# Six 256 KB weight loads over five iterations in place of two of 768 KB, and eight small VectorE operations moved from the last pair to the head

### What does this kernel compute?

```python
mod = (_silu(L0_c) @ L0_wmod).reshape(L0_c.shape[0], 6, 1, -1)
sa, ca, ga, sb, cb, gb = (mod[:, i] for i in range(6))
ga = (2 * (ga >= 0) - 1) * jnp.maximum(jnp.abs(ga), 0.25)
gb = (2 * (gb >= 0) - 1) * jnp.maximum(jnp.abs(gb), 0.25)
h = _layernorm(x, axis=-1) * (1 + ca) + sa
x = x + ga * attention(h, Wq, Wk, Wv, Wo, rel_emb)
h = _layernorm(x, axis=-1) * (1 + cb) + sb
x = x + gb * ffn(h, gate_w, w1, b1, w2, b2, sw1, sb1, sw2, sb2)
```

### What does the change do?

The six blocks of the FFN weights (512 columns, 256 KB each) are sent one by one in the order in which they are split, each with a semaphore of its own. They go behind the spreads of iterations 1, 2, 3 (two of them), 4 and 5. The bytes stay the same. `gates_from_mod`, eight small operations with three drains, is called on VectorE between the first and the second maxima of pair 1, in the head, and no longer in the last pair.

```diff
@@
-        ffn_in = [sem("ffn_in0"), sem("ffn_in1")]
+        ffn_in = [sem(f"ffn_in{k}") for k in range(FFN_BLOCKS)]
@@
+            def load_ffn(k):
+                cols = slice(W1 + FFN_ORDER[k] * PAIR_COLS, W1 + (FFN_ORDER[k] + 1) * PAIR_COLS)
+                sp.dma_start(w_raw[:, cols], ins["w"][:, cols]).then_inc(ffn_in[k], 16)
@@ the loop of SyncE, it in 0..7, behind spread(it + 2)
-                if it == 1:
-                    sp.dma_start(w_raw[:, W1:W2], ins["w"][:, W1:W2]).then_inc(ffn_in[0], 16)
-                if it == 2:
-                    sp.dma_start(w_raw[:, W2:WCOLS], ins["w"][:, W2:WCOLS]).then_inc(ffn_in[1], 16)
+                if it in (1, 2, 3):
+                    load_ffn(it - 1)
+                if it in (3, 4, 5):
+                    load_ffn(it)
@@ GpSimd, ffn_weights_lo(k)
-                    pool.wait_ge(ffn_in[0], 16)
+                    pool.wait_ge(ffn_in[k], 16)
@@ ScalarE, ffn_weights_hi(k)
-                act.wait_ge(ffn_in[1], 16)
+                act.wait_ge(ffn_in[2 * k + 1], 16)
@@ VectorE, head
             tops(1, 0)
+            gates_from_mod()
             tops(1, 1)
@@ VectorE, last pair
             band(LAST - 1, 1, 3)
-            gates_from_mod()
             band(LAST, 0, 0)
```

### Where does the old version spend its time?

The page is one execution under the profiler, slowest core; times in us unless marked ns, Lnnn a source line. Parts: engine busy times, 40 slices in busy tenths (PEclk is TensorE's granted clock), DMA queues, the critical chain, the costliest instruction groups (busy, mean ns, idle before and its releaser), DMA issues.

```text
span 140.9 us, 3538 instructions; the slowest of 8 cores (138.2 to 141.0 us)
## 1 busy us (share of the span) xinstructions
PE 130.1 (92%) x1328; PEld 72.3 (51%) x1331; DVE 110.1 (78%) x233; ACT 79.9 (57%) x213; POOL 84.5 (60%) x105
## 2 busy tenths in 40 slices
PE   6999999989999984999999999999889999999970
PEld 2433344644664653556557566465466983344420
DVE  0877959999999992999999999964777768895430
ACT  4236568846775780777778668545737213664520
POOL 1326056975698696389779949849886995000000
PEclk9999999999999999999999999999999999999996
DMA  4895699938949879924672953850000000000002
GB/s 103 207 202 179 145 193 218 194 86 193 163 126 194 264 165 191 297 26 99 133 109 56 180 113 72 159 112 1 0 5 0 5 0 0 0 0 0 5 0 77
DMA packets 10946, 15.04 MB, mean 107 GB/s; under 512 B 1392, under 2 KB 7568, under 8 KB 10928
## 3 DMA queue, kind: packets, MB, share of 16 engines
q1 hardware_dynamic: 10640, 14.57, 47.7%
q10 hardware_dynamic: 288, 0.23, 0.8%
HBM read 8.06 MB, written 0.43 MB: 60 GB/s over the span
## 4 chain that ended last, share of the span: by engine, by line
PE 80%; DVE 10%; ACT 3%; issue 3%; POOL 1%; DVEq 0%; POOLq 0%; ACTq 0%
PE twin L1246 10%; PE twin L1257 8%; PE twin L1226 6%; PE twin L1284 5%; PE twin L1119 5%; PE twin L1286 5%; PE twin L1285 5%; PE twin L1335 3%; PE twin L1326 3%; PE twin L1160 2%; PE twin L1508 2%; PE twin L1494 2%; PE twin L1510 2%; PE twin L1497 2%; PE twin L1495 2%
## 5 line engine op out<-in xcount | busy, mean ns | idle before, releaser
L546 POOL TENSOR_TENSOR probs_lo<-probs 128x512 f16<-128x512 f32 x62 | 63.1, 1041 | 16.5 <-DVE probs L950 16.5
L940 DVE TENSOR_REDUCE row_max<-twin 128x2 f32<-128x1024 f32 x28 | 34.2, 1221 | 6.2 <-PE twin L1226 5.5
L662 ACT ACTIVATE probs<-twin 128x294 f32<-128x294 f32 (+1 forms) x64 | 23.1, 360 | 15.4 <-PE twin L1257 12.7
L950 DVE TENSOR_TENSOR probs<-twin,exp_bias 128x218 f32<-128x218 f32 (+1 forms) x64 | 27.9, 444 | 3.6 <-ACT twin L664 3.6
L664 ACT ACTIVATE twin<-twin 128x218 f32<-128x218 f32 (+1 forms) x64 | 26.1, 408 | 0.0
L1286 PE MATMUL twin<-v_hi,probs_lo 128*128 128x65 f16 x240 | 23.4, 193 | 2.2 <-issue 2.2
L1246 PE MATMUL twin<-op_a 128*128 128x512 f16 x64 | 24.5, 382 | 0.7 <-DVE probs L950 0.7
L1284 PEld LDWEIGHTS twin<-v_hi,probs 128*128 128x128 bf16 x240 | 21.9, 97 | 6.2 <-issue 3.8
L1257 PE MATMUL twin<-op_b 73*128 73x512 f16 x64 | 24.4, 381 | 0.0
L1284 PE MATMUL twin<-v_hi,probs 128*128 128x65 f16 x240 | 23.5, 194 | 0.0
L1285 PE MATMUL twin<-v_lo,probs 128*128 128x64 f16 x240 | 23.4, 193 | 0.0
(11 more groups left out here) (162 smaller groups left out, 230.2 us busy)
## 6 DMA issues: line engine op xcount, KB each, us to landing
op_a<-parts SPq DMA_DIRECT2D x32, 128.0 KB, 2.5
exp_bias<-bias_scratch SPq DMA_DIRECT2D x8, 384.0 KB, 5.6
op_b<-parts SPq DMA_DIRECT2D x16, 128.0 KB, 2.5
w_raw<-in_w SPq DMA_DIRECT2D x7, 256.0 KB, 6.9
w_raw<-in_w SPq DMA_DIRECT2D x2, 768.0 KB, 4.7
x<-in_x SPq DMA_DIRECT2D x1, 256.0 KB, 3.8
w_raw<-in_w SPq DMA_DIRECT2D x2, 128.0 KB, 6.1
wmod<-in_wmod SPq DMA_DIRECT2D x1, 256.0 KB, 8.8
```

Source lines behind the costliest of these rows:

```text
L546: pool.tensor_tensor(probs_lo[:, o:o + S], probs[:, o:o + S], probs[:, o:o + S].bitcast(BF16)[:, 1:2 * S:2], ALU.subtract).then_inc(lo_poo ...
L662: act.activation(probs[:, o + q0:o + q1], st_bank(n, hh, kt)[:, q0:q1], ACT.Exp)
L940: dve.reduce_max(row_max[:, t:t + TPB + 1:TPB], ROUGH[:, :].rearrange("p (h c) -> p h c", c=S), AXX).then_inc(top_done, 2)
L950: dve.tensor_tensor(probs[:, o + q0:o + q1], st_bank(n, hh, kt)[:, q0:q1], exp_bias[:, g2 - c0:g2 - c0 - (q1 - q0):-1], ALU.mult).then_inc ...
```

### What were the times without the change?

| core | span, us | mean granted clock | longest TensorE wait put down to "issue" in 20 to 75 us, us |
|---|---|---|---|
| 0 | 140.9 | 0.992 | 2.2 |
| 1 | 139.9 | 0.999 | 1.2 |
| 2 | 141.0 | 0.992 | 2.2 |
| 3 | 140.3 | 0.994 | 1.1, and 0.6 |
| 4 | 140.2 | 1.000 | 1.4 |
| 5 | 138.2 | 1.000 | none |
| 6 | 140.6 | 0.996 | 1.2, and 0.6 |
| 7 | 138.9 | 0.998 | none |

### Did it help?

The edit saved 1.0% of the run time.

The changed kernel took 142.11 us (median of 9 runs, 141.82 to 142.94), the kernel before in the same series 143.91 us (9 runs). The ratio is 0.990, with a 95% interval of 0.9864 to 0.9937: faster by 1%. The profiled execution took 142.0 us. A ratio here compares fast runs alone, those within 1.5% of their kernel's fastest, so it can lie nearer to 1 than the quotient of the two medians where the kernel before varied more.

What follows compares the result with a forecast made beforehand. The prediction took TensorE to bound the kernel. Its terms were 143.69 - 2.1 (pause) - 0.7 (gates out of the last pair) + 1.0 (gates in the head) = 141.9 us, range 141.0 to 143.6 us.

Steps and rivals of the forecast that it cites:

- The cause that was named: Product with V: TensorE's own instructions arrive late behind FFN load, bias table and pair weights, 1,408 KB together; stops 1.1 to 2.2 us.
- both terms of the gates: Moving the gates' operations: about 0.7 us gained in the last pair, 1.0 us lost in the head.
- the term of the pause: TensorE's stop in the product with V vanishes or nearly so: slowest core from 141.0 to about 138.9 us, gain 2.1 us.
- The step from volume to wait: With 256 KB loads the largest queued group is 896 KB, so TensorE's stop was expected to vanish or nearly so.
- The gates in the last pair: Last pair: with the gates gone from VectorE, TensorE no longer loses 0.75 us waiting; gain about 0.7 us.
- The gates in the head: Head, before the second maxima: group priced at 1.8 us, VectorE idle for 0.79 us there; delay 1.0 us.
- The net of the gates: Head and last pair together: moving the gates costs about 0.3 us net.

### Why was the prediction right?

The forecast was 141.9 us from 143.69, and the changed kernel took 142.11 us where the one before took 143.91: 1.8 us forecast, 1.8 us measured. The cause that was named is the cause, but that the sum comes out so exactly is partly luck: both terms of the gates were too small, on opposite sides, and the term of the pause was read from one execution that was shorter than most.

**Main cause: TensorE's next instructions arrived late, behind the bytes queued for the FFN weights.** The prediction read a pause of TensorE of 1.1 to 2.2 us on six of eight cores, in the product with V near 52 us, as instructions held up by a 768 KB load that was issued 8.5 us earlier. The traces bear it out: the packet of 16 KB on the instruction queue began at 51.2 to 52.6 us on the six cores that paused and at 43.4 and 49.7 us on the two that didn't, and TensorE went on 2.3 to 2.4 us after it in each of the six. 1,661 to 1,989 KB had come through ahead of it. In the kernel before, cores 3 and 6 also had a second pause of 0.6 us, after the second 768 KB load; it ended 2.4 and 2.3 us after the next such packet began, and in the changed kernel it is gone. With the first load alone sent whole, but three iterations later, no core paused and the kernel took 0.986 of the time before (interval 0.978 to 0.995; 141.42 us against 143.66). With the loads split and the gates left where they were it took 0.994 (0.990 to 0.998; 141.77 us against 143.43); with the gates moved and the loads left large, 1.003 (0.997 to 1.008), that is, no difference that can be told. In the changed kernel five cores have no pause and three have one of 0.3 to 0.5 us.

The Trainium skill, page "Runtime: NRT & Kernel Launch", section on the mechanics of instruction fetch, states that instructions come in blocks of 16 KiB, 256 instructions, over a DMA queue that the sequencer drives itself, and calls the cost "mostly hidden". The trace agrees on the block (11 packets, 0.18 MB) and shows one that is not hidden, at 1.1 to 2.25 us.

**The step from volume to wait was right only in part.** The prediction held that 896 KB in a group in place of 1,408 KB makes the block come earlier. Where it did come late in the changed kernel, 1,346 to 1,424 KB were ahead of it, against 1,661 to 1,989 KB, and the pause fell to 0.3 to 0.5 us. But on four cores it came early, at 45.3 to 45.8 us, and on one more at 46.9 us, which was not forecast. And six loads of 256 KB with the same bytes at the two old places gave no pause for instructions either (0.994 of the time before). There SyncE needed 1.5 us in place of 0.6 us to issue three, the bias table followed later, and the block came ahead of it, behind 1,056 to 1,283 KB; whether the later issue or the smaller pieces did this isn't shown. So the volume of a group doesn't forecast the wait. Nor do the bytes ahead of the block alone: one core of the kernel before had 1,740 KB ahead of it and no pause, as its block still began at 49.7 us.

**The gates in the last pair: forecast 0.7 us, measured 1.1 us.** The prediction took the one wait of TensorE that the profile marks there, 0.75 us. The stretch from the first score matmul of the last pair to its product with V went from 3.71 to 2.61 us on core 2. From the start of the output product to the last score it went from 1.78 to 0.86 us, 0.92 us and not 0.75, and the product with V, which came 0.41 us after the last matmul of that score before and 0.23 us now, has the other 0.2 us.

**The gates in the head: forecast 1.0 us, measured 1.6 us.** The group (eight operations and three drains, instructions that hold VectorE's next operation back) was priced at 1.8 us, 0.79 of it hidden in idle time. From its first slow operation to the maxima behind it took 2.4 us (20.6 to 23.0 us): one operation on 128x2 values took 1.15 us and ended with a GpSimd operation on a whole 128x512 tile, at 21.76 and 21.74 us, and a drain held VectorE for another 0.50 us. The Trainium skill, page "SBUF — State Buffer", section "SBUF: two separate sides", says that VectorE and GpSimd share a pair of ports that one of them locks for a whole instruction while the other fully blocks, where VectorE's operation runs in a two-port mode or has two inputs in SBUF. These pairs of ends agree with it, and so do those of the last pair before the change, where two gate operations of 0.85 us ended at 101.15 and 102.15 us and GpSimd's at 101.13 and 102.13 us.

**The net of the gates** is then 1.6 - 1.1, and 0.1 us more at the end of the kernel, 0.6 us lost on a core, where 0.3 us was forecast. The fastest core of an execution agrees: 138.7 us in the changed kernel against 138.2 us with the loads split alone (medians over the executions). In the time of the slowest core it is at the edge of what shows (1.003, interval 0.997 to 1.008). Part of it is hidden: without the gates in the head, single cores lose 0.6 to 1.0 us there in some executions, and with them these cores are no later than the others. With one small operation in place of the group the kernel took 140.35 us, 1.4 us less than with the group in the last pair and 1.8 us less than with it in the head. That is no clean price of the group: part of it lies behind the last store, where the group has no operation (2.3 to 2.6 us to the end of the span against 3.0 to 3.6 us), and isn't explained.

**The pause: forecast 2.1 us, and the luck in the sum.** The 2.1 us is the slowest core's excess in an execution that took 142.8 us, and it was taken off a median of 143.69 us. In spans the forecast for the slowest core was 141.0 - 2.1 - 0.7 + 1.0 = 139.2 us, and the profiled execution of the changed kernel has 140.3 us: 0.3 us of that is the pause that was left on this core, 0.3 us the gates, and 0.5 us isn't explained. The times agree all the same, since the kernel before is mostly slower than in its profiled execution. A time is 1.7 to 1.9 us above the slowest core's span in both kernels, so its median of 143.91 us stands for a slowest core of about 142.1 us (an estimate), and not of 141.0 us. That the pauses of the slowest of eight cores make up this difference is likely but not shown, as one execution alone was traced.

Left open: why the block is early on one core and late on another of the same kernel. It was early on one core of the kernel before, four or five with either half of the change or both, and each of these is one execution. What holds a late block back is open too: the timing ties the pause to the block, and moving the load removes it, but the traces don't show when the block was asked for.

### What carries over to other kernels?

Where TensorE pauses in the middle of an unrolled loop for "issue", at the same matmul on several cores, look for the packet of the instruction queue and at what was queued ahead of it; then move the large load that nobody waits for away from there, which here brought 1.4% with one constant. Take the times from several executions: here the slowest core of the kernel before spanned 139.6 to 143.7 us in 27 of them, and the profiled one had 141.0 us. The same queue also delays small transfers that are waited for: 1 KB of maxima took up to 5.0 us (with the gates alone moved), and the wait for them cost single cores 0.6 to 1.2 us. Before a group of tiny VectorE operations is moved, count its drains and what GpSimd does at the new place; here a gap of 0.79 us hid only 0.8 us of a group of 2.4 us.

### What was not expected of the hardware?

- In the kernel before, the late block let up to 1,989 KB of other queues go first and came 7.4 to 10.0 us after TensorE's 705th instruction, where an early one, in any of the kernels, mostly needs 0.8 to 1.5 us. The Trainium skill, page "DMA: Bandwidth & Descriptors", section "Queues, rings and completion order", states that a DMA engine takes turns between queues at every packet; by that rule the block would wait for a packet or so. The moment at which it is asked for isn't in the trace, so what holds it isn't shown, but the measured wait is no such short one.
- It is early or late and hardly between. In the kernel before, the changed one and those with one half of the change, each core whose block began within 1.5 us of that instruction has one issue of SyncE just there that took 1.25 to 1.95 us in place of 0.6 us (core 7 before: 43.36 to 44.92 us, block at 43.41). No core of these kernels whose block came later has an issue over 1.0 us between 40 and 50 us. Which of the two brings the other about isn't shown.
- From the start of a late block's packet it took 2.2 to 2.5 us until TensorE ran on, in all 14 stops of all kernels at that matmul, though such a packet takes 0.9 us.
